# New instruction orders on three engines, a closing step of its own, and two subtractions moved from VectorE to GpSimd in a two-layer graph kernel

## What was changed

`Step(B)` no longer runs the whole `pair`: VectorE, TensorE and GpSimd get a `closing`, in which VectorE makes the last low part of r before it adds a result to x. The check that all features are positive moves on VectorE from the end to the pair before it. In the opening, the low parts `h_lo[2,0]` and `h_lo[3,1]` are made by GpSimd instead of VectorE; VectorE's `first_low(1, 1)` comes ahead of `bn(one, 5, 0)`, and `bn(two, 6, 0)` and `out_half(two, 0, 0)` change their places around the node search. ScalarE makes `w_hi` after the high parts of batch 1. The order within `pair` changes on VectorE and ScalarE. What each pair computes stays as it was.

```diff
@@ -80,7 +80,7 @@
         with eng.Fori(0, TURNS) as turn:
             for k in range(LOOP0, LOOP0 + 8, 2):
                 pair(Step(k, turn))
-        for k in range(LOOP0 + 8 * TURNS, B + 2, 2):
+        for k in range(LOOP0 + 8 * TURNS, B, 2):
             pair(Step(k))
 
     with ExitStack() as ctx:
@@ -456,21 +456,21 @@
                 norm_h(s, 3, 1)
                 high_h(s, 3, 0)
                 high_h(s, 3, 1)
+                count_positive(s, 0)
                 relu_half(s, 0, 0)
                 relu_half(s, 0, 1)
+                copy_sums(s, 2)
                 high_r(s, 0, 0)
+                relu_tops(s, 0)
                 high_r(s, 0, 1)
-                count_positive(s, 0)
-                copy_sums(s, 2)
-                relu_tops(s, 0)
-                relu_tops(s, 1)
                 relu_half(s, 1, 0)
                 high_r(s, 1, 0)
+                relu_tops(s, 1)
                 relu_half(s, 1, 1)
                 norm_h(s, 4, 0)
-                high_r(s, 1, 1)
                 norm_h(s, 4, 1)
                 high_h(s, 4, 0)
+                high_r(s, 1, 1)
                 high_h(s, 4, 1)
 
             def opening():
@@ -478,37 +478,37 @@
                 norm_h(one, 2, 0)
                 high_h(one, 2, 0)
                 norm_h(one, 2, 1)
+                norm_h(one, 3, 0)
+                norm_h(one, 3, 1)
+                high_h(one, 3, 0)
+                high_h(one, 3, 1)
                 act.wait_ge(consts_loaded, 48)
                 nc.scalar.activation(w_hi[:], w_t[:], ACT.Copy).then_inc(w_ready, 1)
-                norm_h(one, 3, 0)
-                high_h(one, 3, 0)
-                norm_h(one, 3, 1)
-                high_h(one, 3, 1)
                 copy_sums(one, 2)
                 norm_h(two, 2, 0)
-                count_positive(two, 0)
                 norm_h(two, 2, 1)
                 high_h(two, 2, 0)
                 high_h(two, 2, 1)
                 norm_h(two, 3, 0)
+                count_positive(two, 0)
+                high_h(two, 3, 0)
                 norm_h(two, 3, 1)
-                high_h(two, 3, 0)
                 high_h(two, 3, 1)
+                relu_tops(two, 0)
                 relu_half(two, 0, 0)
                 copy_sums(two, 2)
                 relu_half(two, 0, 1)
                 high_r(two, 0, 0)
+                relu_half(two, 1, 0)
                 high_r(two, 0, 1)
-                relu_half(two, 1, 0)
+                relu_tops(two, 1)
+                high_r(two, 1, 0)
+                relu_half(two, 1, 1)
                 norm_h(two, 4, 0)
-                relu_half(two, 1, 1)
                 norm_h(two, 4, 1)
-                relu_tops(two, 0)
-                high_r(two, 1, 0)
-                relu_tops(two, 1)
-                high_r(two, 1, 1)
                 high_h(two, 4, 0)
                 high_h(two, 4, 1)
+                high_r(two, 1, 1)
 
             opening()
             run_pairs(act, pair)
@@ -566,10 +566,8 @@
 
             def fix_tops(s, off):
 
-                if s.has(off, B) and not (isinstance(s.turn, int) and s.k + off == B - 1):
-                    fix_batch(s, off)
-
-            def fix_batch(s, off):
+                if not s.has(off, B):
+                    return
                 bb = s.k + off
                 i, e, after = bb % XS, bb % 2, (bb // 2 + 1) % 2
                 nodes = load_idx(e, bb // 2 % PAIRS)
@@ -584,9 +582,6 @@
                                                    delta[:, after, :, e, t:t + 1], ALU.subtract)
                 last.then_inc(q["last_fixed" if last_batch else "fixed"], 1)
 
-            def last_fix(s):
-                if isinstance(s.turn, int) and s.k == B:
-                    fix_batch(s, -1)
 
             def keep_flag(s, off):
                 if not s.has(off, B):
@@ -598,7 +593,6 @@
                 nc.gpsimd.tensor_copy(spot, signs[0:2, g:g + 1]).then_inc(q["flags_ready"], 1)
 
             def pair(s):
-                last_fix(s)
                 low_h(s, 2, 0)
                 low_h(s, 3, 1)
                 fix_tops(s, -2)
@@ -614,15 +608,22 @@
                 first_power(2)
                 pool.wait_ge(w_ready, 1)
                 nc.gpsimd.tensor_tensor(w_lo[:], w_t[:], w_hi[:].bitcast(F32), ALU.subtract).then_inc(w_ready, 1)
+                first_power(3)
+                pool.wait_ge(q["h_lo_pool"], 2)
+                low_h(two, 2, 0)
+                gather(one, 2)
+                low_h(two, 3, 1)
+                power(two, 4)
                 keep_flag(two, 0)
-                first_power(3)
-                gather(one, 2)
-                power(two, 4)
                 gather(two, 2)
-                pool.wait_ge(q["h_lo_pool"], 4)
+
+            def closing(s):
+                fix_tops(s, -1)
+                fix_tops(s, -2)
 
             opening()
             run_pairs(pool, pair)
+            closing(Step(B))
             general_pool(pool)
 
         @block.vector
@@ -817,21 +818,17 @@
 
             loaded = []
 
-            def find_least(s):
-
-                if not isinstance(s.turn, int) or s.k != B:
+            def least_flag(s):
+
+                if not isinstance(s.turn, int) or s.k != B - 2:
                     return
                 dve.wait_ge(q["flags_ready"], B // 2)
                 nc.vector.tensor_reduce(least_signs[0:2], flags[0:2], AX.X, ALU.min).then_inc(q["least_steps"], 1)
                 dve.wait_ge(q["least_steps"], 1)
                 nc.vector.tensor_scalar(least[0:2], least_signs[0:2], N - 0.5, None, ALU.is_lt
                                         ).then_inc(q["least_ready"], 1)
-
-            def keep_least(s):
-
-                if isinstance(s.turn, int) and s.k == B:
-                    dve.wait_ge(ident_loaded, 16)
-                    loaded.append(load_least(dve))
+                dve.wait_ge(ident_loaded, 16)
+                loaded.append(load_least(dve))
 
             nc.vector.memset(ones[:], 1.0).then_inc(memsets_done, 1)
             nc.vector.memset(sim[:, N:], -2.0).then_inc(memsets_done, 1)
@@ -864,7 +861,7 @@
 
                 dve.wait_ge(q["h_hi_ready"], C * b + c + 1)
                 nc.vector.tensor_tensor(h_lo[:, b, c], h_f[:, b, c], h_hi[:, b, c].bitcast(F32), ALU.subtract
-                                        ).then_inc(q["h_lo_vec" if c else "h_lo_pool"], 1)
+                                        ).then_inc(q["h_lo_pool" if c == b % 2 else "h_lo_vec"], 1)
 
             def opening():
                 zero, one, two = Step(-4), Step(-2), Step(0)
@@ -872,98 +869,102 @@
                 bn(zero, 4, 1)
                 bn_end(zero, 4)
                 first_variance(0)
+                bn(zero, 5, 0)
                 first_shift(0)
-                bn(zero, 5, 0)
                 bn(zero, 5, 1)
                 bn_end(zero, 5)
+                first_variance(1)
                 first_low(0, 0)
-                first_variance(1)
                 first_high(0, 1)
+                first_shift(1)
                 bn(one, 4, 0)
-                first_shift(1)
+                bias_parts()
                 bn(one, 4, 1)
-                bias_parts()
                 first_low(0, 1)
                 bn_end(one, 4)
                 first_low(1, 0)
+                first_variance(2)
+                first_low(1, 1)
                 bn(one, 5, 0)
-                first_low(1, 1)
                 bn(one, 5, 1)
-                first_variance(2)
-                bn(two, 4, 0)
                 first_shift(2)
                 top_first(one, 2)
+                bn_end(one, 5)
                 top_drop(one, 2)
-                bn_end(one, 5)
+                first_variance(3)
                 top_rest(one, 2)
+                first_shift(3)
                 top_next(one, 2)
-                first_variance(3)
                 top_find(one, 2)
-                first_shift(3)
                 top_clamp(one, 2)
-                first_low(2, 1)
+                low_h(two, 2, 1)
+                bn(two, 4, 0)
+                low_h(two, 3, 0)
                 bn(two, 4, 1)
-                first_low(2, 0)
+                sum_top(two, 0)
                 bn(two, 5, 0)
-                sum_top(two, 0)
-                first_low(3, 1)
-                first_low(3, 0)
+                bn_end(two, 4)
                 small_vectors(two, 0)
                 bn(two, 5, 1)
-                bn_end(two, 4)
+                bn(two, 6, 0)
+                top_first(two, 2)
                 bn_end(two, 5)
-                top_first(two, 2)
+                top_drop(two, 2)
                 variance(two, 4)
-                top_drop(two, 2)
                 top_rest(two, 2)
+                low_r(two, 0, 0)
                 shift(two, 4)
-                low_r(two, 0, 0)
                 top_next(two, 2)
                 low_r(two, 0, 1)
                 top_find(two, 2)
                 top_clamp(two, 2)
+                low_r(two, 1, 0)
                 out_half(two, 0, 0)
```

(53 more changed lines are left out.)

## What the kernel has to compute

```python
def _construct_adj(x, k):
    fv = x.mean(axis=1)
    nf = fv / norm(fv)
    sim = nf[:, :, None] * nf[:, None, :]
    _, idx = jax.lax.top_k(sim, k + 1)
    idx = idx[..., 1:]
    adj = zeros(N, N).at[row, idx].set(1.0)
    adj = jnp.maximum(adj, jnp.swapaxes(adj, 1, 2))
    return adj.at[d, d].set(1.0)

def _gc(x, adj, W, b):
    deg = adj.sum(axis=2, keepdims=True)
    h = x @ W.T + b
    return jnp.einsum('bij,bjh->bih', adj / deg, h)

h = jnp.maximum(_layernorm(x, axis=-1), 0.0)       # x: (32, 256, 1024)
adj_g = _construct_adj(h, 8)
r = relu(_gc(swap(h), adj_g, adj, b1))
x = x + swap(_gc(r, adj_g, adj, b2))
```

## Baseline

| what | value |
|---|---|
| time, median of 3 runs (lowest to highest) | 471.5 us (471.15 to 473.74) |
| profiled execution, time and span | 472.48 us, span 470.5 us |
| TensorE busy | 451.5 us (96%) |
| VectorE busy | 422.9 us (90%) |
| ScalarE busy | 333.0 us (71%) |
| GpSimd busy | 206.7 us (44%) |
| chain that ended last, by engine | TensorE 86%, VectorE 8%, issue 3% |
| TensorE's waits, in total | for `h_lo` 4.7 us, for `h_hi` 3.0 us, for `cols` 2.3 us, for `pick_row` 2.0 us, for `r_lo` 0.2 us |
| small product in a later pair, on the chain | 0.81 us |

### One profiled run, no edit

One profiled execution on the slowest core, in us unless ns is written; L12 is line 12 of the kernel. 1 busy time (PEld: TensorE's weight loads), 2 busy tenths in 40 slices (PEclk: granted clock), 3 DMA queues, 4 the chain that ended last, 5 costly groups with the idle time before them and its releaser, 6 DMA issues.

```text
span 470.5 us, 7952 instructions
## 1 busy us (share of the span) xinstructions
PE 451.5 (96%) x2078; PEld 353.0 (75%) x2078; DVE 422.9 (90%) x776; ACT 333.0 (71%) x561; POOL 206.7 (44%) x580
## 2 busy tenths in 40 slices
PE   6689899999999999999999999999999999999994
PEld 6367678787787878778787878878787877878883
DVE  6999989999999999999999999999999999878454
ACT  3588866868697786869688686869768586964540
POOL 0230624626454552635465372645446274544131
PEclk9799889999999999999999999999999999999998
DMA  8900026072452527253261616245260622122224
GB/s 313 411 19 2 1 91 229 40 265 94 169 191 91 185 101 254 84 220 137 100 256 65 235 56 265 92 153 204 89 259 8 267 91 102 79 89 91 90 91 182
DMA packets 18330, 67.75 MB, mean 144 GB/s; under 512 B 1408, under 2 KB 1792, under 8 KB 18304
## 3 DMA queue, kind: packets, MB, share of 16 engines
q1 hardware_dynamic: 18304, 67.44, 38.0%
HBM read 33.88 MB, written 33.55 MB: 143 GB/s over the span
## 4 chain that ended last, share of the span: by engine, by line
PE 86%; DVE 8%; issue 3%; DMA 1%; ACT 0%; POOL 0%; DVEq 0%; POOLq 0%
PE ps_main L982 72%; PE ps_fv L1070 11%; PE ps_top L1051 3%; DVE stats L680 3%; DVE h_lo L866 1%; DMA x_sb<-x_in 1%; PE ps_main L994 1%; DVE sim_rest L648 1%; DVE found L659 1%; DVE x_sb L758 1%; DVE r_lo L774 1%; DVE top L638 0%; DVE top L654 0%; DVE mv L687 0%; ACT sim L386 0%
## 5 line engine op out<-in xcount | busy, mean ns | idle before, releaser
L441 ACT ACTIVATE r_f<-ps_main,relu_bias 128x1024 f32<-128x1024 f32 x64 | 71.1, 1114 | 105.9 <-PE ps_main L982 70.6
L583 POOL TENSOR_TENSOR x_sb<-x_sb,delta 128x2 f32 x256 | 58.0, 267 | 88.7 <-DVE x_sb L758 63.5
L562 POOL TENSOR_TENSOR cols<-h_hi,h_lo 128x2 f32 x256 | 55.8, 258 | 72.0 <-DVE idx L665 64.2
L758 DVE SCALAR_TENSOR_TENSOR x_sb<-ps_main,bias,x_sb 128x1024 f32<-128x1024 f32 x63 | 80.6, 1279 | 7.1 <-PE ps_main L982 5.9
L408 ACT ACTIVATE h_f<-x_sb,neg_mr,rstd 128x1024 f32<-128x1024 f32 x64 | 78.8, 1233 | 8.6 <-DVE neg_mr L699 8.6
L535 POOL TENSOR_TENSOR h_lo<-h_f,h_hi 128x1024 fp32r<-128x1024 f32 x28 | 69.0, 2463 | 35.7 <-ACT h_hi L418 35.7
L774 DVE SCALAR_TENSOR_TENSOR r_lo<-r_f,r,r_hi 128x1024 fp32r<-128x1024 f32 x64 | 81.1, 1269 | 3.2 <-ACT r_hi L451 3.2
L680 DVE BATCH_NORM_STATS2 stats<-x_sb 128x6 f32<-128x512 f32 x128 | 81.5, 679 | 2.3 <-DMA x_sb<-x_in 2.3
L982 PE MATMUL ps_main<-h_hi,w_lo 128*128 128x512 f32 x256 | 82.7, 405 | 0.1
L982 PE MATMUL ps_main<-h_hi,w_hi 128*128 128x512 f32 x256 | 81.2, 399 | 0.0
L982 PE MATMUL ps_main<-r_hi,w_lo 128*128 128x512 f32 x252 | 79.2, 396 | 0.0
(11 more groups left out here) (69 smaller groups left out, 496.7 us busy)
## 6 DMA issues: line engine op xcount, KB each, us to landing
out<-x_sb SPq DMA_DIRECT2D x31, 1024.0 KB, 4.0
x_sb<-x_in SPq DMA_DIRECT2D x30, 1024.0 KB, 5.0
x_sb<-x_in SPq DMA_DIRECT2D x4, 512.0 KB, 5.3
out<-x_sb SPq DMA_DIRECT2D x1, 512.0 KB, 4.7
out<-x_sb SPq DMA_DIRECT2D x2, 256.0 KB, 4.8
w_t<-w_t_in SPq DMA_DIRECT2D x1, 256.0 KB, 8.4
ident<-ident_in SPq DMA_DIRECT2D x1, 64.0 KB, 16.1
bias<-b_in SPq DMA_DIRECT2D x2, 1.0 KB, 8.5
```

The lines of the kernel that those rows point to most:

```text
L441: nc.scalar.activation(r_f[:, e, m], ps_main[:, m * N:(m + 1) * N], ACT.Relu, bias=relu_bias[:, g, m, e:e + 1], scale=1.0 / DEG ** 2, accu ...
L562: last = nc.gpsimd.tensor_tensor(cols[:, g, :, e, t:t + 1], h_hi[:, sl, :, bass.ds(v, 1)].bitcast(F32), h_lo[:, sl, :, bass.ds(v, 1)].bitc ...
L583: last = nc.gpsimd.tensor_tensor(x_sb[:, i, :, bass.ds(v, 1)], x_sb[:, i, :, bass.ds(v, 1)], delta[:, after, :, e, t:t + 1], ALU.subtract)
L758: nc.vector.scalar_tensor_tensor(out=part, in0=ps_main[:, m * N:(m + 1) * N], scalar=bias2[:, m:m + 1], in1=part, op0=ALU.add, op1=ALU.add ...
```

## Measured

The edit saved 1.0% of the run time.

The kernel after took 466.39 us (median of 4 runs, 465.74 to 467.88) beside 471.32 us for the kernel before (median of 4, 470.50 to 473.74): a ratio of 0.9899, 95% interval 0.9866 to 0.9931, so 4.9 us less. The profiled execution took 467.88 us, with a span of 466.0 us.

A forecast was written before the change was run, and what follows sets the result against it. TensorE was taken to bound the kernel from about 66 us to the last product, leaving gains in the opening and a last wait: 1.2 + 1.4 + 3.3 + 0.2 - 0.5 = 5.6 us less, so 466.0 us, range 463.5 to 470.2 us.

The forecast's parts named there:

- the 2.29 us of wait: TensorE's wait before the first small product: the correction ends before GpSimd's subtraction; some 1.4 us go, about 0.9 us stay.
- The earlier first product: Opening: 1.28 us of statistics leave the path to TensorE's first product; node search and GpSimd subtractions carry about 1.2 us on.
- The clock: Products behind TensorE's wait: with the wait mostly gone, the low clock there should go too, 3.3 us won.
- The relus placed later: ScalarE: relus placed later may give back 0.5 us.
- The end: Last wait of 0.2 us, for the low part of r, counted as won.
- The slower side: Every pair: VectorE serves TensorE late, 0.7 us in each of 14 pairs, giving 475.7 us; chance of slower 0.08.

## Review

### Why the forecast time was right and some of its steps were not

**The main cause.** Most of the 4.9 us was gained because VectorE's small corrections came to stand ahead of a subtraction of GpSimd instead of running into it. In the kernel before, the last correction (two instructions on 128 x 8 elements) took 2.57 us while GpSimd's `h_lo` took 2.35 us; the sum over the picked columns stood behind it, and TensorE waited 2.29 us for that sum. In the kernel after the correction takes 0.43 us and TensorE does not wait. The experiment that shows it is the kernel before with one pair of statistics moved from in front of the corrections to behind them, and nothing else: the sum came 2.1 us earlier and the kernel took 467.55 us, 3.6 us less, ratio 0.9924. The forecast was that the correction would end before the subtraction started, and this step was right. Its size was not: of the 2.29 us of wait 1.4 us were to go, and all of it went.

**A second collision, which the forecast did not have.** In the kernel before, VectorE's next two subtractions ran into GpSimd's next one and took 4.52 us; with the statistics moved they took 2.69 us, in the kernel after 2.31 us. Behind them stands the bias that the relus ahead of TensorE's second product need: 61.96 us in the kernel before, 58.22 us with the statistics moved, 59.68 us after.

**What else gave.** At the shortest spans, the kernel with the one moved call gives 2.7 us (468.2 to 465.5 us), the rest of the new opening 1.1 us (464.4 us), and the closing with the new pairs 0.6 us (463.8 us), together 4.4 us. The medians divide it otherwise: 3.6 us for the moved call, nothing for the rest of the opening (467.85 us), and 1.5 us for the closing and the pairs. Only the share of the moved call is clear of the noise, and how the rest divides stays open.

**The earlier first product, forecast as 1.2 us won: wrong in its sign.** The reasoning was that a pair of statistics (1.28 us) taken from in front of the last low part of batch 1, with an earlier node search, would start TensorE's first big product earlier. It started 1.1 us later, at 26.76 us instead of 25.70 us. VectorE began that low part 0.4 us sooner (19.04 against 19.46 us), but the granted clock was 0.57 between 12 and 24 us (0.72 before). The last two groups of sums took 1.91 and 1.86 us, where the last took 1.08 us at full clock in the kernel before, and they, not VectorE, set the time: TensorE went without a pause from the sums through 60 filling matmuls (3.92 us in both kernels) to the product. The step counted VectorE's path alone and held TensorE's clock fixed. Putting one shift back in its old place, which let the first sums start 0.6 us earlier, left the time as it was (466.61 us). The node search of batches 2 and 3 was not earlier either: it ended at 49.33 us instead of 47.77 us, and at 47.99 us with that one shift put back, in an execution without a fall of the clock between 36 and 48 us. With the two subtractions of GpSimd back on VectorE the kernel took 468.45 us, some 2 us more, so what they gave, the other new orders and the clock took away. Which of the new orders took how much was not measured.

**The clock, forecast as 3.3 us won: right at its place, but other low stretches grew.** The product behind the wait takes 2.86 us instead of 5.04 us and the small one 0.81 us instead of 1.92 us, as forecast. But the mean clock of the profiled executions is 0.982 after and 0.983 before: the low stretch of the opening lasted to 23 us instead of 21 us, and a new one came at 36 to 40 us. How much the fall by itself costs was measured by filling the wait with 32 small matmuls. The clock stayed at 1.00 and 2.3 us were gained in that stretch of the profiled execution, but the kernel before gained only 0.7 us in the median (470.65 us), and its shortest span stayed the same (468.3 against 468.2 us). With the statistics moved the shortest span fell by 2.7 us at like mean clock (0.989 against 0.988). So VectorE's delay, more than the clock behind it, is what the change removed.

By the Trainium skill, "TensorE: Matmul & The Clock Gate", What's actually happening, a clock gate passes half of the pulses when TensorE was idle. The low level in these traces agrees with a half: the granted clock was 0.50 between 57 and 61 us of the kernel before. The same twelve matmuls took 5.04 us there and 2.87 us at 1.00, which is less than double.

**The relus placed later, forecast as 0.5 us lost: not seen as such.** TensorE waited 0.36 us for an addition to x at the start of the loop's first product, and for no relu.

**The end, forecast as 0.2 us won: 0.5 us.** With the low part of r made before the addition, the stretch from the small product to the last product takes 6.5 us instead of 7.0 us (450.64 to 457.12 us, before 454.32 to 461.31 us).

**The slower side did not come.** It was that VectorE, at 25.72 of 27.00 us, would be late in every pair. TensorE is busy for 27.00 of 27.00 us in both kernels, with VectorE at 24.75 us after. The new pairs with the old openings took 472.03 us, no gain and no measurable loss.

So the forecast of 466.0 us, beside 466.39 us measured, was near partly by luck. In the two profiled executions 4.2 us were won up to the last product (the parts that follow are rounded). In front of the small product it was 0.5 us, where 1.2 + 1.4 = 2.6 us had been forecast: the first big product came 1.1 us later, the wait of 2.29 us went whole, and 0.7 us were lost between them. From the small product to the second product it was 3.1 us (3.3 us forecast), and at the end 0.5 us (0.2 us forecast). The 0.5 us that the relus were to cost did not come. The lost 2.1 us in front were thus partly made up, and the gain of 4.9 us in the medians stayed 0.7 us below the forecast sum of 5.6 us (which, taken from 471.5 us, gives 465.9 us).

### What to carry to other kernels

Before moving work to another engine, look in the timeline for tiny instructions that take as long as a neighbour's big one beside them: moving one call past three others gave 3.6 us here, beside 4.9 us for the whole change. One such collision shifts the late engine into the next one, so follow it to its next two or three deliveries. Do not count the slow matmuls behind a wait as won before a run has shown it: with the wait filled they took 2.3 us less in the trace, and the median fell by 0.7 us. Where the clock falls at changing times, compare executions with like mean clock, as well as medians.

### What the runs showed of the hardware

GpSimd's subtraction of two tensors holds up some of VectorE's instructions for its whole length and others not at all. A pair of `TENSOR_SCALAR` instructions on 128 x 8 elements took 2.57, 2.58 and 2.63 us beside it and 0.36 to 0.44 us otherwise. Two `TENSOR_TENSOR` subtractions took 4.52 and 4.55 us beside one, against 2.35 us at 35.10 us in the kernel before, where none ran. The `TENSOR_REDUCE` (0.16 us) and the addition from PSUM (1.27 us) went through beside the same subtraction. The Trainium skill, "SBUF — State Buffer", Who interferes with whom, says that VectorE and GpSimd share one pair of ports as an exclusive lock held for the whole instruction, that `tensor_scalar` and a `tensor_tensor` with both inputs in SBUF can be caught by it, and that `tensor_reduce` cannot on this chip; the traces agree in all three.

The length of a wait alone does not tell whether the clock falls behind it. It fell behind a wait of 2.29 us in the kernel before and, near 36 us, behind one of 1.30 us in the kernel after. With one shift of VectorE put back it stayed at 1.00 there behind a wait of 0.99 us. But it also stayed at 1.00 between 24 and 48 us in the kernel before and in the one with the moved statistics, where TensorE waited 1.58 and 1.32 us at 34 us. Executions of the kernel before had mean clocks from 0.976 to 0.988 and spans from 468.2 to 471.9 us. What decides between them stays open.
